# Attention beside a mixture of experts on one core: token numbers on ScalarE, the experts table earlier, attention steps spread over eight iterations, and expert rows mixed by diagonal products

## The edit

1. The product of `hot_hi` with the token numbers moves from GpSimd (two operations of 128x624) to ScalarE (16 of 128x78). The first normalisation of groups 2 and 3 moves from GpSimd to ScalarE, the second one of group 0 from ScalarE to GpSimd. VectorE makes `hot_hi` in one operation.
2. VectorE works out the experts table before it waits for the inverse. ScalarE copies both first weight tiles and the first gathered rows ahead of `q_negated(0)` and `raised(0)`.
3. The attention steps of a group take 8 iterations: `value_of` and `v_of` are at step 6 and `turn_k` and `turned` at step 7 (5 and 6 before).
4. ScalarE makes 32 matrices with a mixing weight on the diagonal, one per iteration from the fourth on. After the attention TensorE forms the weighted sum of the two expert rows in PSUM, and VectorE alone adds it to `acc`. Before, ScalarE, VectorE and GpSimd did this by elementwise operations.
5. The first scores after the loop stand ahead of the last `down`, and `summed_to` ahead of `masked`.

```diff
-            def token_of(k):
-                ks = slice(k * NT, (k + 1) * NT)
-                pool.wait_ge(hot_hi_set, TOP_K - k)
-                nc.gpsimd.tensor_tensor(hot_hi[:, 0, ks, :], hot_hi[:, 1, ks, :], token_no[:, ks].unsqueeze(2).to_broadcast([P, NT, NS]),
-                                        ALU.mult).then_inc(hot_token_set, 1)
...
-            for g in range(NG):
-                normed(g)
-            pool.wait_ge(number_set, 2)
-            token_of(1)
-            token_of(0)
+            normed(0)
+            normed(1)
+            normed_again(0)
+            normed_again(1)
...
+            def tokens_of(t):
+                nc.scalar.activation(hot_hi[:, 0, t:NA:NT, :], hot_hi[:, 1, t:NA:NT, :], ACT.Copy,
+                                     scale=token_no[:, t:t + 1]).then_inc(hot_token_set, 1)
...
+            normed(2)
+            normed(3)
+            gained(0)
+            act.wait_ge(number_set, 2)
+            act.wait_ge(hot_hi_set, 1)
+            for t in range(NT):
+                tokens_of(t)
             act.wait_ge(half_bg_set, 1)
             act.wait_ge(minus_bq_set, 1)
-            gained(0)
             gated(0)
-            q_negated(0)
...
             weights_of(0, e[0])
-            raised(0)
+            weights_of(1, e[1])
             act.wait_ge(first_ready, 1)
             nc.scalar.copy(yx[:, YR - 3, D:2 * D], Y_BANK[:, D:2 * D]).then_inc(first_set, 1)
-            weights_of(1, e[1])
+            q_negated(0)
+            raised(0)
...
-                if step == 6 or j == 2:
+                if step == 7 or j == 2:
                     turned(g or 0)
-                if j == FULL - 2:
+                if j == 0:
                     act.wait_ge(top_d_set, 1)
                     nc.scalar.activation(turn_d[:, :], top_d[:, :], ACT.Tanh, scale=0.5).then_inc(turn_d_set, 1)
+                if 3 <= j:
+                    act.wait_ge(mix_set, TOP_K)
+                    t, k = (j - 3) // TOP_K, (j - 3) % TOP_K
+                    nc.scalar.activation(diag[:, t, k, :], ident[:, :], ACT.Copy, scale=mix[:, t, k:k + 1]).then_inc(diag_set, 1)
...
-                if step == 5:
+                if step == 6:
                     pe.wait_ge(q_set, g + 1)
                     value_of(g)
-                if step == 6:
+                if step == 7:
                     pe.wait_ge(v_set, g + 1)
                     turn_k(g)
...
+            pe.wait_ge(turn_set, NG)
+            scores(IN_LOOP)
             down(FULL - 1, e[(FULL - 1) % EB])
...
+            pe.wait_ge(y_set, FULL)
+            pe.wait_ge(hT_set, FULL)
+            pe.wait_ge(diag_set, NA)
+            for g in range(NT // BACK):
+                pe.wait_ge(y_back[g], 16)
+                wait(pe, out_set, g - 2)
+                for n in range(BACK):
+                    for k in range(TOP_K):
+                        last = nc.tensor.matmul(SUM_BANK[g % 3][:, n * D:(n + 1) * D], diag[:, BACK * g + n, k, :],
+                                                y_in[:, BACK * g + n, k, :], start=k == 0, stop=k == 1)
+                last.then_inc(sum_ready, 1)
```

More of the change, by code:

```diff
@@ L26 @@
 IN_LOOP = 9
-POOL_GROUPS = (2, 5)
+STEPS = 8
 def build(nc, x, xT_in, w_qkv, wvT_in, w_gate, w_proj, vectors, b_proj, gwT_in, w13T_in, w2T_in, out):
@@ L76, in build @@
         count = sb("count", [P, P], F16)
-        token_no = sb("token_no", [P, NA], F16)
+        token_no = sb("token_no", [P, NT])
         none = sb("none", [P, (NT + 1) * E], BF16)
@@ L118, in build @@
         k_lin = sb("k_lin", [P, 2, GW])
+        diag = sb("diag", [P, NT, TOP_K, P])
         scaled = sb("scaled", [P, 2, NUM, D])
@@ L204, in build @@
         rest_y_ready, rest_y_set, rest_stored = (sem(n) for n in ("rest_y_ready", "rest_y_set", "rest_stored"))
-        summed_pool, summed_dve = sem("summed_pool"), sem("summed_dve")
-        second_set = sem("second_set")
-        out_pool_set, out_dve_set = sem("out_pool_set"), sem("out_dve_set")
+        diag_set, sum_ready, out_set = sem("diag_set"), sem("sum_ready"), sem("out_set")
         LOGIT_BANK = bank[0:4]
@@ L221, in build @@
         rest = range(FULL, NS)
-        dve_groups = [g for g in range(NT // BACK) if g not in POOL_GROUPS]
+        SUM_BANK = (bank[2], bank[4], bank[5])
         def numerators(h, c1):
@@ L236, in prep_step @@
             for g, j0 in PREP.items():
-                if 0 <= j - j0 < 7:
+                if 0 <= j - j0 < STEPS:
                     return g, j - j0
@@ L273, in _ @@
             for g in range(NG):
-                sp.wait_ge(xn_set[g], 1)
+                sp.wait_ge(xn_set[g], 1 if g < 2 else 4)
                 sp.dma_start(xn_view[:, 4 * g:4 * g + 4, :], xn[:, 4 * g:4 * g + 4, :]).then_inc(xn_stored, 16)
@@ L286, in _ @@
             for g in range(NT // BACK):
[L287 to L290, removed]
+                sp.wait_ge(out_set, g + 1)
                 sp.dma_start(out_t[:, BACK * g:BACK * (g + 1), :], acc[:, BACK * g:BACK * (g + 1), :]).then_inc(out_stored, 16)
@@ L316, in _ @@
             nc.gpsimd.memset(v1[:, :, D:D + 1], 1.0).then_inc(ones_set, 1)
-            nc.gpsimd.iota(token_no[:, :], pattern=[[0, TOP_K], [1, NT]], base=1, channel_multiplier=NT,
+            nc.gpsimd.iota(token_no[:, :], pattern=[[1, NT]], base=1, channel_multiplier=NT,
                            allow_small_or_imprecise_dtypes=True).then_inc(number_set, 1)
@@ L338, in normed_again @@
                 pool.wait_ge(again_set, g // 2 + 1)
-                pool.wait_ge(xn_set[g], 1)
+                pool.wait_ge(xn_set[g], 1 if g < 2 else 4)
                 nc.gpsimd.tensor_tensor(xn2[:, gs, :], xn[:, gs, :], bcast_d(again[:, gs]), ALU.mult).then_inc(xn2_set[g], 1)
-            def token_of(k):
-                ks = slice(k * NT, (k + 1) * NT)
-                pool.wait_ge(hot_hi_set, TOP_K - k)
-                nc.gpsimd.tensor_tensor(hot_hi[:, 0, ks, :], hot_hi[:, 1, ks, :], token_no[:, ks].unsqueeze(2).to_broadcast([P, NT, NS]),
-                                        ALU.mult).then_inc(hot_token_set, 1)
             for g in range(NG):
                 moved(g)
-            for g in range(NG):
-                normed(g)
-            pool.wait_ge(number_set, 2)
-            token_of(1)
-            token_of(0)
+            normed(0)
+            normed(1)
+            normed_again(0)
+            normed_again(1)
             def gather(j):
@@ L371, in _ @@
                 gather(j)
-                if j in (2, 5, 8):
+                if j in (5, 8):
                     normed_again(j // 3 + 1)
@@ L388, in _ @@
                         in_=yx[:, j % YR, 0:D], in_offset=None).then_inc(rest_stored, 16)
[L390 to L401, removed]
         @block.scalar
@@ L428, in deviation, with normed @@
                 nc.scalar.activation(sd[:, 1, hs], total[:, hs], ACT.Sqrt, bias=eps2[:, 0:1], scale=(1.0 + LN_EPS) / D).then_inc(sd_set, 1)
-            def normed_again(g):
-                act.wait_ge(again_set, g // 2 + 1)
-                act.wait_ge(xn_set[g], 1)
+            def normed(g):
+                act.wait_ge(moved_set, g + 1)
+                act.wait_ge(inv_set, g // 2 + 1)
                 for t in range(4 * g, 4 * g + 4):
-                    nc.scalar.activation(xn2[:, t, :], xn[:, t, :], ACT.Copy, scale=again[:, t:t + 1]).then_inc(xn2_set[g], 1)
+                    nc.scalar.activation(xn[:, t, :], xn[:, t, :], ACT.Copy, scale=inv[:, 0, t:t + 1]).then_inc(xn_set[g], 1)
+            def tokens_of(t):
+                nc.scalar.activation(hot_hi[:, 0, t:NA:NT, :], hot_hi[:, 1, t:NA:NT, :], ACT.Copy,
+                                     scale=token_no[:, t:t + 1]).then_inc(hot_token_set, 1)
             def gained(g):
@@ L465, in _ @@
             deviation(1)
-            normed_again(0)
-            act.wait_ge(sd_set, 4)
             nc.scalar.activation(warm[:, 1:2], eps[:, :], ACT.Exp)
@@ L550, in _ @@
                 scale(h, min(NUM * (h + 1), NT))
[L551 to L555, removed]
         @block.vector
@@ L620, in _ @@
             inverse_of(1)
+            nc.vector.tensor_tensor(hot_hi[:, 1, :, :], count[:, 0:NS].unsqueeze(1).to_broadcast([P, NA, NS]),
+                                    part[:, 1, :].unsqueeze(2).to_broadcast([P, NA, NS]), ALU.is_equal).then_inc(hot_hi_set, 1)
             for k in (1, 0):
                 ks = slice(k * NT, (k + 1) * NT)
-                nc.vector.tensor_tensor(hot_hi[:, 1, ks, :], count[:, 0:NS].unsqueeze(1).to_broadcast([P, NT, NS]),
-                                        part[:, 1, ks].unsqueeze(2).to_broadcast([P, NT, NS]), ALU.is_equal).then_inc(hot_hi_set, 1)
                 nc.vector.tensor_tensor(hot_lo[:, ks, :], count[:, :].unsqueeze(1).to_broadcast([P, NT, P]),
                                         part[:, 0, ks].unsqueeze(2).to_broadcast([P, NT, P]), ALU.is_equal).then_inc(hot_lo_set, 1)
+            dve.wait_ge(tile_no_set, 1)
```

(32 more changed lines are left out.)

## The computation

```python
xn = _layernorm(x)
# attention, with a second layernorm of its own, g and b
xn2 = layernorm(xn) * ln_g + ln_b
q, k, v = split(xn2 @ w_qkv + b_qkv)
k = k * sigmoid(xn2 @ w_gate + b_gate)
q, k = elu(q) + 1, elu(k) + 1
attn = causal_mask(q @ k.T)
a = (attn @ v) / (sum(q * cumsum(k)) + 1e-6) @ w_proj + b_proj
# experts: HIDDEN = 352, 8 experts, the best 2 of each token
scores = softmax(xn @ gate_w.T)
weights, indices = top_k(scores, 2); weights /= sum(weights)
f = sum_k weights_k * ((silu(xn @ w1[e_k].T) * (xn @ w3[e_k].T)) @ w2[e_k].T)
out = x + a + f
```

## Baseline

| | before |
|---|---|
| time, median of 3 | 166.35 us |
| the profiled execution's own time | 165.08 us |
| its span | 163.3 us |
| TensorE matmul busy | 133.1 us (82%) |
| VectorE busy | 97.1 us (59%) |
| ScalarE busy | 86.3 us (53%) |
| GpSimd busy | 98.3 us (60%) |
| mean granted TensorE clock | 0.923 |

### Its profile

One profiled execution on the slowest core, in us unless ns is written; L12 is line 12 of the kernel. 1 busy time (PEld: TensorE's weight loads), 2 busy tenths in 40 slices (PEclk: granted clock), 3 DMA queues, 4 the chain that ended last, 5 costly groups with the idle time before them and its releaser, 6 DMA issues.

```text
span 163.3 us, 3088 instructions
## 1 busy us (share of the span) xinstructions
PE 133.1 (82%) x998; PEld 115.2 (71%) x998; DVE 97.1 (59%) x265; ACT 86.3 (53%) x205; POOL 98.3 (60%) x110
## 2 busy tenths in 40 slices
PE   7899473848999997999998899999599999687000
PEld 3586121437998887998888899789599999576000
DVE  0298998524744728544574744472923568545994
ACT  0359930075666476377549376658337675112810
POOL 7055599588877777777766567566324447402910
PEclk9956978599999999999999999999969999999955
DMA  3999517511111122111111111111000111139335
GB/s 123 309 351 427 239 66 254 225 39 48 45 41 48 53 63 47 49 48 52 62 36 52 34 45 46 41 45 37 30 20 16 32 32 36 38 121 287 124 102 155
DMA packets 10400, 16.01 MB, mean 98 GB/s; under 512 B 1968, under 2 KB 6704, under 8 KB 10256
## 3 DMA queue, kind: packets, MB, share of 16 engines
q1 hardware_dynamic: 5744, 9.64, 17.2%
q0 software_dynamic: 2240, 4.59, 9.6%
q10 hardware_dynamic: 2400, 1.57, 3.3%
HBM read 11.41 MB, written 4.39 MB: 97 GB/s over the span
## 4 chain that ended last, share of the span: by engine, by line
PE 67%; DVE 11%; issue 7%; POOL 5%; ACT 4%; DMA 3%; ACTq 1%; SPq 0%; DVEq 0%; POOLq 0%
PE bank L909 27%; PE bank L919 13%; POOL hot_hi L345 3%; PE bank L794 3%; DMA early<-in_xT 3%; PE bank L927 3%; PE bank L810 3%; DVE early L771 2%; POOL xn L334 2%; PE bank L813 2%; PE bank L817 2%; PE bank L782 2%; PE bank L916 2%; PE bank L929 2%; PE bank L807 2%
## 5 line engine op out<-in xcount | busy, mean ns | idle before, releaser
L909 PE MATMUL bank<-yx,wx 128*128 128x128 f32 x420 | 54.1, 280 | 2.6 <-ACT yx L496 2.1
L364 POOL DMA_INDIRECT y_rows<-yx,dest x35 | 35.9, 1027 | 28.9 <-ACT yx L510 25.2
L909 PEld LDWEIGHTS bank<-yx,wx 128*128 128x128 f32 x420 | 50.9, 196 | 3.0 <-issue 2.3
L705 DVE SCALAR_TENSOR_TENSOR silu<-silu,bank 128x384 f32<-128x384 f32 x35 | 19.4, 554 | 42.7 <-ACT silu L504 42.7
L358 POOL DMA_INDIRECT xs<-xn_rows,source x35 | 34.4, 983 | 11.4 <-issue 9.6
L919 PE MATMUL bank<-w2T,hT 128*128 (+1 forms) x210 | 30.0, 279 | 1.3 <-DVE hT L709 1.2
L919 PEld LDWEIGHTS bank<-w2T,hT 128*128 128x128 f32 (+1 forms) x210 | 26.4, 193 | 2.3 <-issue 2.2
L504 ACT ACTIVATE silu<-bank 128x384 f32<-128x384 f32 x35 | 17.2, 491 | 20.0 <-PE bank L909 20.0
L480 ACT COPY wx<-w13T 128x704 f32 x35 | 27.1, 775 | 1.0 <-issue 1.0
L510 ACT COPY yx<-bank 128x256 f32<-128x256 f32 (+1 forms) x35 | 12.7, 364 | 18.8 <-PE bank L919 18.6
L709 DVE TENSOR_TENSOR hT<-silu,bank 128x384 f32<-128x384 f32 x35 | 19.4, 554 | 1.2
(11 more groups left out here) (136 smaller groups left out, 202.4 us busy)
## 6 DMA issues: line engine op xcount, KB each, us to landing
w13T<-in_w13T SPq DMA_DIRECT2D x1, 2816.0 KB, 9.6
early<-y_rows SPq DMA_DIRECT2D x8, 256.0 KB, 4.9
w2T<-in_w2T SPq DMA_DIRECT2D x1, 1536.0 KB, 7.2
acc<-in_x ACTq DMA_DIRECT2D x4, 256.0 KB, 7.7
xn_rows<-xn SPq DMA_DIRECT2D x4, 256.0 KB, 2.8
out<-acc SPq DMA_DIRECT2D x8, 128.0 KB, 1.9
xs<-xn_rows,source POOLq DMA_INDIRECT x35, 2.6
y_rows<-yx,dest POOLq DMA_INDIRECT x35, 2.3
```

Source lines behind the costliest of these rows:

```text
L364: nc.gpsimd.indirect_dma_start(out=y_rows[:, :], out_offset=bass.IndirectOffsetOnAxis(ap=dest[:, j:j + 1], axis=0), in_=yx[:, j % YR, 0:D] ...
L705: nc.vector.scalar_tensor_tensor(silu[:, j % 2, :], silu[:, j % 2, :], 1.0, UP_BANK[j % 2][:, 0:HP], ALU.add, ALU.mult).then_inc(silu_set, 1)
L909: last = nc.tensor.matmul(dst[j % 2][:, cs], wx[:, j % 2, w, cs], xsT(j), start=True, stop=True)
```

## A guess before measuring

Outside the ends TensorE was taken to bound the kernel. Opening 3.2, query waits 2.3, low clock 1.2, diagonals -1.2 and end 3.3 sum to 8.8 us off 166.35: 157.5 us, 8 in 10 between 153.5 and 162.0.

## Timing with the edit

The edit saved 5.7% of the run time.

The changed kernel takes 155.29 us (median of 4 runs, 154.31 to 157.06) against 165.82 us for the kernel before in the same comparison; the ratio is 0.9434 with a 95% interval of 0.927 to 0.9599. Taken once more on another chip, unaltered, it took 155.59 us (154.66 to 156.21) against 165.36 us, ratio 0.9437 (0.9364 to 0.951). That is 10.5 us off in the first comparison and 9.8 us in the second; the forecast was 8.8 us off, to 157.5 us. The ratios leave out executions that took over 1.5% longer than the fastest of the same kernel, while the medians include them.

A forecast was written before the change was run, and what follows sets the result against it.

The forecast's parts named there:

- TensorE bounds the loop, and three places hold it back: Whole kernel: outside the ends TensorE runs the expert tiles nearly without a gap; opening, loop and end hold it back.
- Loop: 2.3 us of the waits come back: Loop, before the value products: TensorE waits 3.8 us for the query; an iteration more of room takes about 2.3 us of it.
- Loop: 1.2 us of low clock come back, because the longest wait brings it about: Loop, tile after the longest query wait: it takes 2.77 us where others take 1.58; some 1.2 us come back.
- Loop: the 32 diagonals take 9.6 us of ScalarE, and 1.2 us of it shows: Loop, on ScalarE: 32 diagonals at 0.30 us each cost 9.6 us; most iterations have room, so 1.2 us is charged.
- End: the mixing on TensorE takes 7.7 us and gains 2 us: End, mixing: 64 matmul instructions of about 0.12 us take 7.7 us; last addition near 159 instead of 161.09, gaining 2 us.
- End: 1.3 us more from the scores pulled ahead and an undisturbed VectorE: End: scores pulled into the last wait and VectorE left undisturbed give 1.3 us more.
- Opening: the token numbers start 1.5 to 2 us earlier on ScalarE: Opening: 16 ScalarE pieces, 4.8 us at most against 5.02 on GpSimd, start an estimated 1.5 to 2 us earlier.
- Opening: the rows' copy ahead of the exponential: Opening, on ScalarE: first gathered rows copied before the 1.05 us exponential; with the earlier token numbers, 3.2 us expected.
- the 3.2 us: Opening: whole expected gain, from earlier token numbers and the rows' copy ahead of the exponential together.
- the end (3.3 against 4.3): End: 3.3 us expected, 2 us from the mixing and 1.3 us from scores pulled ahead and an undisturbed VectorE.

## Looking back

### Why the prediction was right, and where its steps missed

The kernel became faster because TensorE, which bounds it, waits less. The largest single cause is in the loop: TensorE stood before the value products for the query, 3.8 us in three waits, and the eighth iteration between the query and its use removes them. With seven iterations put back alone the kernel took 158.93 us, and its loop grew from 101.8 to 104.8 us; by the ratios to the kernel before that is 2.8 us of the 9.8, and it is the only part that the time alone shows beyond its interval. The other parts are read from the stretches of the profiles (opening, loop, attention behind it, mixing of the expert rows): about 2.7 us for the new opening (three profiles with the old one against five with the new), 1.9 us net for the mixing on TensorE, and 1.4 us net for the running state ahead of the mask. Put back alone, these gave 157.84, 157.88 and 156.3 us, on a chip where the kernel before took 0.8 us longer than on the one where the changed kernel took 155.59 us; by the ratios only 0.8, 0.5 and 0.3 us, with an uncertainty of nearly 2 us each. The rest was not isolated (the scores pulled ahead of the last `down` are in it).

- **TensorE bounds the loop, and three places hold it back.** Right. At the full clock its busy time there stays the same, 98 to 98.5 us, and only the idle time and a tile at the lower clock went.
- **Loop: 2.3 us of the waits come back.** Right in mechanism, too small: 3.0 us by the run with seven iterations. With the rest of the change in place, the diagonals on ScalarE among it, those waits measured 4.7 us and not 3.8.
- **Loop: 1.2 us of low clock come back, because the longest wait brings it about.** The gain is in the profiles (TensorE is busy in the loop for 99.6 us before and 98.5 us after), but the cause as stated fell, and what brought the low clock stays open. With seven iterations put back the same wait was 2.43 us, longer than the 2.14 us before, and the clock stayed at 2.4 GHz. The Trainium skill, "TensorE: Matmul & The Clock Gate", section "What's actually happening", says that a monitor sets the clock by how busy the engine has been recently. The trace of the kernel before agrees, as a tile at half the clock followed an idle stretch; but in the other trace a slightly longer one at the same place was followed by the full clock.
- **Loop: the 32 diagonals take 9.6 us of ScalarE, and 1.2 us of it shows.** Nearly right. One diagonal takes 0.405 us and not 0.30, so 13.0 us in all; the loop without them was 0.8 us shorter. ScalarE had the room for the rest.
- **End: the mixing on TensorE takes 7.7 us and gains 2 us.** Right: the 64 instructions took 7.8 us, and the stretch from the last numerator to the last addition gained 1.7 us. Against the old mixing put back alone, behind the faster attention, it is 2.7 us.
- **End: 1.3 us more from the scores pulled ahead and an undisturbed VectorE.** This is the step that missed most. The attention behind the loop gained 3.0 us, and 2.3 us of that is a swap of two operations of VectorE that the forecast did not price. It now adds the running state, for which TensorE waits before its next scores, before it masks the scores just made. With the mask first again, a chunk took 1.36 us instead of 0.90. Only 1.4 us of it is left at the last addition, because with the slower attention the mixing became 0.9 us shorter: it waits less for the rows that are read back from DRAM, behind a scatter of 2.3 us and a reading of 5.0 us. The other 0.7 us of the attention's gain goes with the scores pulled ahead of the last `down`: TensorE's wait in front of that `down` is 0.6 us instead of 1.2.
- **Opening: the token numbers start 1.5 to 2 us earlier on ScalarE.** This missed. In the two profiles compared they start 7.7 us after the first work on the table of places, against 7.9 us before, and the list of sources is ready 13.9 us after it in both; over all eight profiles the start is on average 0.7 us earlier and the list 0.4 us. Three things stand against the gain. ScalarE has first to normalise the groups that it took over, in 2.44 us, and to copy the turned first group, in 0.76 us. It waits for the inverse deviations of those groups, which VectorE works out at the end of its chain. And that chain became longer, 3.8 to 4.8 us up to `hot_hi` against 2.9 to 3.5, as GpSimd's second normalisation now runs beside it: one product of `place` took 1.12 us, against 0.28 us with the old opening. The Trainium skill, "GPSIMD Engine Reference", "Specifications", names this contention: GpSimd shares its SBUF interfaces with VectorE, and instructions of VectorE with two SBUF inputs meet it. The trace agrees, and in the other direction too: each half of `hot_lo` fell from 3.13 us beside GpSimd to 2.24 us without it.
- **Opening: the rows' copy ahead of the exponential.** Right, and too small: it was put at the 1.2 to 1.7 us that the token numbers leave of the 3.2 us, and it is nearly all of the opening's gain. From the list of sources to the first tile the three profiles with the old opening took 6.1 to 6.6 us and the five with the new one 4.1 to 4.3. Not the exponential of 1.05 us alone stood before the copy, but a weight copy of 0.78 us too, which the earlier experts table lets go before the gather.

The sum was 8.8 us and the time fell by 9.8. In the two profiles compared the opening was too high by 1.4 us (3.2 against 1.8), and the loop (2.3 against 3.4) and the end (3.3 against 4.3) too low by 2.1 us together. By all eight profiles the opening gave 2.7 us, so there the sum was nearly right, though by luck: the token numbers gave a quarter of what was put on them and the copy of the rows more.

### What to carry to other kernels

Where one engine runs nearly without a gap, ask of every wait in front of it how many iterations lie between the producer and the wait; one more iteration took 3 us off here, and no run shows a cost. In a chain between two engines, put first the operation whose result the other engine needs for its next step, and behind it the one that itself waits for that other engine. Work moved to another engine gains only if it starts earlier there: write down what it stands behind on the new engine, and what the engine that it left will now run beside.

### What the runs showed of the hardware

- The length of one wait does not decide TensorE's granted clock: a tile at 1.2 GHz (2.77 us, against 1.50) followed a wait of 2.14 us in one trace, and one of 2.43 us at the same place in another trace was followed by 2.4 GHz throughout.
- A copy of a 128x128 identity with a scale per partition takes 0.405 us on ScalarE when it stands alone, while twelve such scaled copies of expert rows in a row took 3.60 us, 0.30 us each.
- VectorE's small operations beside a running GpSimd operation can take several times as long: 1.12 us against 0.28 us for the same 128x128 product, and 3.13 us against 2.24 us for the same comparison of 128x2048.
